# Segment maxima of the attention softmax: one scan each way, one exchange of carries, masked corrections by head

## Chip, cores and metric

The kernel runs on one core of one Trainium2 chip. The metric is the device time of one execution in microseconds (us). The kernel before took 7796.29 us, the median of three runs (7793.39 to 7796.79).

## What is computed

Two graph layers with residuals and layer norms over 6250 nodes and 206250 edges, sorted by destination. All data is float32. The change lies in the softmax of the first layer. For each edge and each of four heads there is a logit `a`; the reference normalises it over all edges with the same destination:

```python
amax = jax.ops.segment_max(a, dst, num_segments=n)
amax = jnp.where(jnp.isfinite(amax), amax, 0.0)
ex = jnp.exp(a - amax[dst])
den = jax.ops.segment_sum(ex, dst, num_segments=n)
alpha = ex / (den[dst] + 1e-16)
```

The kernel computes `ex` for all edges at once and divides by `den` later, in the output stage.

## The kernel before

`gnn` runs its stages one behind the other, each in an `nc.Block()`, at whose end all engines meet: `attention_input` (node norms and tables), `attention_edges` (404 steps of 512 edges, which leaves the logits in `alpha` and the values in DRAM), `segment_softmax` (lines 784 to 894, the stage that the diff touches), `attention_aggregate` (452 steps of one-hot matmuls, lines 907 to 1006), `attention_output`, `conv_edges` (452 steps) and `conv_output`.

`segment_softmax` wants each edge's maximum over its segment, that is, over the run of edges with the same destination. Edges lie in order along partitions: partition p holds edges 1664 p to 1664 p + 1663 (`SCANT` is 1664), so a segment can go on from one partition into the next. The steps, by engine:

- SP loads three shifted copies of the destinations (line 818) and `dcol`, for the next stage (line 819). No one in this stage waits for the latter but SP.
- TensorE transposes the logits into this layout, 52 transposes in 16 groups, four of them for each head (line 827); ScalarE copies each group out of PSUM into `logit` (line 848).
- VectorE compares each destination with its neighbours (line 870) and makes of it a gate, +BIG where the segment goes on and -BIG where it begins (line 872). `whole` says of each partition and direction whether its gates are all open (a reduction, line 873), and `whole4` repeats that by head (line 874).
- VectorE scans, with `state = max(min(state, gate), data)`, so that a running maximum starts anew at each segment (line 882). It does so in two passes for each direction and head: the first with the initial value -BIG, only to get each partition's last value (`ends`, line 886); the carries from partition to partition are then worked out; the second pass scans the same data again with that carry as the initial value. Direction 0 reads `logit` and writes `forward`, direction 1 reads `forward` backwards and writes `backward`, which lies in `alpha`.
- The carries, once for each direction: TensorE transposes `ends` and `whole4` to four rows (lines 832, 833), VectorE copies them (line 888) and scans along the 128 partitions (line 889), TensorE transposes the result back (line 835), VectorE copies it to `first` (line 892). TensorE waits on `ended` and `carried`, VectorE on `swapped` and `returned`.
- VectorE subtracts the maxima from all heads in one instruction (line 894, semaphore `shifted`). ScalarE waits for it, takes the exponential of each head (line 851), and then copies the heads, transposed back by TensorE (line 841), into `alpha` in 16 instructions (line 854).

`link` gives an instruction a semaphore increment and makes VectorE wait for it before it goes on. Instructions on one engine run in the order of the code. The order of the work around the change is given by these semaphores and by the two ends of the block. In the next stage ScalarE reads `alpha` (lines 952 to 961), POOL multiplies (line 943), VectorE makes one-hot rows, multiplies and adds (lines 966 to 991), TensorE sums (line 1003).

Of the kernel before, what the change touches and what calls it, by code (L numbers as in the profile page):

```python
# [21 lines left out]
ALU = mybir.AluOpType  # L22
ACT = mybir.ActivationFunctionType
AX = mybir.AxisListType.X
# [3 lines left out]
P = 128  # L28
NODES = 6250
EDGES = 206250  # L30
CS, CV, H, AS, AV, NB = 64, 32, 4, 16, 8, 16
# [6 lines left out]
SCANT = SCANG * P  # L38
WY = 224
BIG = 1.5e38  # L40
# [53 lines left out]
def wait(eng, sem, value):  # L94

    if not isinstance(value, int) or value > 0:
        eng.wait_ge(sem, value)
# [686 lines left out]
def segment_softmax(nc, g):  # L784

    w, banks, io, alpha = g["w"], g["banks"], g["io"], g["alpha"]
    with ExitStack() as ctx:  # L790
        def sb(name, shape, dt=F32):
            return ctx.enter_context(nc.sbuf_tensor(f"sm_{name}", shape, dt))

        def sem(name):
            return ctx.enter_context(nc.semaphore(f"sm_{name}"))
        logit = sb("logit", [P, H, SCANT])
        forward = sb("forward", [P, H, SCANT])

        backward = alpha[:, :, :].rearrange("p t h -> p (t h)").rearrange("p (h t) -> p h t", h=H)
        dst = [sb(f"dst{i}", [P, SCANT], I32) for i in range(3)]  # L800
        gate = sb("gate", [P, 2, SCANT])
        whole, whole4 = sb("whole", [P, 2]), sb("whole4", [P, 2, H])
        ends = sb("ends", [P, 2, H])
        rows = sb("rows", [H, 2, 2, P])
        carry = sb("carry", [H, 2, P + 2])
        first = sb("first", [P, 2, H])
        loaded, turned, kept, chain, ended, swapped, carried, returned, shifted, exped, back, back_kept = (
            sem(x) for x in ("loaded", "turned", "kept", "chain", "ended", "swapped", "carried", "returned",
                             "shifted", "exped", "back", "back_kept"))
        columns_in = sem("columns_in")  # L810
        groups = [(h, j, min(4, SCANG - 4 * j)) for h in range(H) for j in range(-(-SCANG // 4))]
        by_group = alpha[:, :, :].rearrange("p (q g) h -> p h g q", g=SCANG)

        with nc.Block() as block:
            @block.sync
            def _(sp):
                for i in range(3):
                    sp.dma_start(dst[i][:, :], io["dst3"][i]).then_inc(loaded, 16)
                sp.dma_start(g["dcol"][:, :], io["dcol"]).then_inc(columns_in, 16)
                sp.wait_ge(columns_in, 16)  # L820

            @block.tensor
            def _(pe):
                for n, (h, j, cnt) in enumerate(groups):
                    wait(pe, kept, n - 3)
                    for i in range(cnt):
                        ins = pe.transpose(banks[n % 4][:, P * i:P * i + P], by_group[:, h, 4 * j + i, :], w("ident"))
                    ins.then_inc(turned, 1)
                for d in range(2):

                    pe.wait_ge(ended, d + 1)
                    pe.transpose(banks[4][0:H, 0:P], ends[:, d, :], w("ident"))
                    pe.transpose(banks[4][0:H, P:2 * P], whole4[:, d, :], w("ident")).then_inc(swapped, 1)
                    pe.wait_ge(carried, d + 1)
                    pe.transpose(banks[5][:, 0:H], carry[0:H, d, 2 * d:2 * d + P], w("ident")[0:H, 0:H]).then_inc(returned, 1)
                for n, (h, j, cnt) in enumerate(groups):
                    pe.wait_ge(exped, h + 1)
                    wait(pe, back_kept, n - 3)
                    for i in range(cnt):
                        at = P * (4 * j + i)  # L840
                        ins = pe.transpose(banks[n % 4][:, P * i:P * i + P], logit[:, h, at:at + P], w("ident"))
                    ins.then_inc(back, 1)

            @block.scalar
            def _(act):
                for n, (h, j, cnt) in enumerate(groups):
                    act.wait_ge(turned, n + 1)
                    act.activation(logit[:, h, 512 * j:512 * j + P * cnt], banks[n % 4][:, 0:P * cnt], ACT.Copy).then_inc(kept, 1)
                act.wait_ge(shifted, 1)
                for h in range(H):  # L850
                    act.activation(logit[:, h, :], logit[:, h, :], ACT.Exp).then_inc(exped, 1)
                for n, (h, j, cnt) in enumerate(groups):
                    act.wait_ge(back, n + 1)
                    act.activation(by_group[:, h, 4 * j:4 * j + cnt, :],
                                   banks[n % 4][:, 0:P * cnt].rearrange("p (g q) -> p g q", q=P), ACT.Copy).then_inc(back_kept, 1)

            @block.vector
            def _(dve):
                links = [0]

                def link(ins):

                    links[0] += 1
                    ins.then_inc(chain, 1)
                    dve.wait_ge(chain, links[0])

                dve.memset(carry[:, :, :], -BIG)
                dve.wait_ge(loaded, 48)
                for d in range(2):
                    ins = dve.tensor_tensor(gate[:, d, :], dst[0][:, :], dst[1 + d][:, :], ALU.is_equal)  # L870
                link(ins)
                link(dve.tensor_scalar(gate[:, :, :], gate[:, :, :], 2 * BIG, -BIG, ALU.mult, ALU.add))
                link(dve.tensor_reduce(whole[:, :], gate[:, :, :], AX, ALU.min))
                link(dve.tensor_copy(whole4[:, :, :], whole[:, :].unsqueeze(2).to_broadcast([P, 2, H])))
                dve.wait_ge(kept, len(groups))
                for d, (out, data) in enumerate(((forward, logit), (backward, forward))):
                    def flip(x):
                        return x[:, ::-1] if d else x

                    def scans(initial):  # L880
                        for h in range(H):
                            ins = dve.tensor_tensor_scan(flip(out[:, h, :]), flip(gate[:, d, :]), flip(data[:, h, :]),
                                                         initial(h), ALU.min, ALU.max)
                        return ins
                    link(scans(lambda h: -BIG))
                    dve.tensor_copy(ends[:, d, :], out[:, :, 0 if d else SCANT - 1]).then_inc(ended, 1)
                    dve.wait_ge(swapped, d + 1)
                    link(dve.tensor_copy(rows[:, d, :, :], banks[4][0:H, 0:2 * P].rearrange("p (a q) -> p a q", a=2)))
                    dve.tensor_tensor_scan(flip(carry[:, d, 1:P + 1]), flip(rows[:, d, 1, :]), flip(rows[:, d, 0, :]),
                                           -BIG, ALU.min, ALU.max).then_inc(carried, 1)  # L890
                    dve.wait_ge(returned, d + 1)
                    link(dve.tensor_copy(first[:, d, :], banks[5][:, 0:H]))
                    link(scans(lambda h: first[:, d, h:h + 1]))
                dve.tensor_tensor(logit[:, :, :], logit[:, :, :], backward, ALU.subtract).then_inc(shifted, 1)

def step_loads(sp, at, table, free, loads):
# [658 lines left out]
```

## Time and profile before

| | us |
|---|---|
| median of three runs | 7796.29 |
| the profiled execution's own time | 7796.84 |
| its span, first to last instruction | 7795.0 |
| VectorE busy in it | 7584.8 (97%) |
| TensorE matmul busy | 6866.9 (88%) |
| ScalarE busy | 5297.6 (68%) |
| POOL busy | 5328.5 (68%) |
| softmax stage, first TensorE transpose to last copy into `alpha` | 4507.9 to 4615.7 |

All rows come from one profiled execution, whose times are counted from the start of its span. In rows, PE is TensorE, PEld its weight load, DVE VectorE, ACT ScalarE; L882 is line 882 of the kernel. A row `out<-in partitions x elements` names the tensors of an instruction; an `x4` at the end merges four alike in a row, and the time beside the start is then that of all four. What stands in brackets is the idle time ahead of it on its engine and what ended it. "PEclk" is the granted clock of TensorE as a share of its full speed.

### The profile page before, as it was taken

Reading aid. Unit: us, or ns where it says so; the run is one execution under the profiler, and the core shown is the slowest. Engines: PE = TensorE matmul, PEld = TensorE weight load, DVE = VectorE, ACT = ScalarE, POOL = GpSimd, SP = SyncE. Lnnn points to the kernel's source line nnn. Section 1 sums busy time; section 2 is a strip of 40 time slices with the busy share of each in tenths; the row PEclk is TensorE's granted clock in tenths of the full one; section 3 lists DMA queues with packets and bytes.
Section 4 is the critical chain, followed back from the end, with each engine's and each line's share of the span. In section 5 each row is a group of like instructions: output and inputs, shape, how many; then the busy total and the mean of one; then the engine's idle time right before and its main releaser. Section 6 shows DMA issues by size and latency. Waiting matters only on the chain. (4 is left out here: it accounts for less than half of the span.)

```text
span 7795.0 us, 201142 instructions
## 1 busy us (share of the span) xinstructions
PE 6866.9 (88%) x48227; PEld 5793.5 (74%) x48227; DVE 7584.8 (97%) x16901; ACT 5297.6 (68%) x18642; POOL 5328.5 (68%) x5500
## 2 busy tenths in 40 slices
PE   5999998999999989999999949997999999999998
PEld 4888888888888888888888848886666666666666
DVE  6999999999999999999999979998999999999999
ACT  3666666666666666666666633335888888888886
POOL 4777777777777777777777417773777777777774
PEclk7999999999999999999999979998999999999999
DMA  4444444444444444444444337772333333333332
GB/s 124 113 112 109 108 108 108 108 109 108 109 108 108 108 108 108 109 109 108 108 108 108 87 99 237 236 215 65 94 94 94 94 93 94 94 94 93 94 94 69
DMA packets 873836, 865.73 MB, mean 111 GB/s; under 512 B 472096, under 2 KB 681376, under 8 KB 873248
## 3 DMA queue, kind: packets, MB, share of 16 engines
q0 software_dynamic: 241920, 413.20, 21.6%
q1 hardware_dynamic: 631264, 447.63, 20.6%
q10 hardware_dynamic: 576, 4.01, 0.1%
q8 instruction: 33, 0.54, 0.0%
q14 instruction: 43, 0.35, 0.0%
HBM read 715.80 MB, written 148.44 MB: 111 GB/s over the span
## 5 line engine op out<-in xcount | busy, mean ns | idle before, releaser
L1235 POOL DMA_INDIRECT agg<-tab_conv,ce_idx x1808 | 1785.8, 988 | 652.8 <-issue 549.9
L470 POOL DMA_INDIRECT ae_from_src<-tab_src,ae_idx x1616 | 1531.0, 947 | 817.9 <-issue 515.7
L474 POOL DMA_INDIRECT ae_from_dst<-tab_dst,ae_idx x1616 | 1541.4, 954 | 492.3 <-issue 491.1
L1327 PE MATMUL psum<-ce_prod,ce_plain 128*128 128x384 f32 x3616 | 1550.7, 511 | 4.1 <-ACT ce_prod L1303 4.1
L1303 ACT ACTIVATE ce_prod<-ce_raw,ce_y 128x64 f32<-128x64 f32 x5424 | 1464.8, 333 | 0.0
L1301 ACT ACTIVATE ce_prod<-ce_raw,ce_y 128x160 f32<-128x160 f32 x1808 | 753.0, 416 | 431.6 <-DVE ce_raw L1254 429.2
L1329 PEld LDWEIGHTS psum<-ce_prod,ce_plain 128*128 128x128 f32 x3616 | 687.8, 190 | 479.8 <-issue 1.8
L706 ACT ACTIVATE ae_first_t<-psum 128x512 f32<-128x512 f32 (+1 forms) x1212 | 732.1, 604 | 454.9 <-PE psum L611 454.9
L620 PE MATMUL psum<-pack_sb,ae_second 128*128 128x128 f32 x3232 | 507.3, 279 | 402.6 <-DVE ae_second L572 401.0
L631 PE MATMUL psum<-pack_sb,ae_first_t 128*128 128x200 f32 x3232 | 839.3, 341 | 3.7 <-ACT ae_mapped L719 3.7
L611 PE MATMUL psum<-pack_sb,ae_first 128*128 128x128 f32 (+1 forms) x4848 | 746.7, 277 | 0.0
L620 PEld LDWEIGHTS psum<-pack_sb,ae_second 128*128 128x128 f32 x3232 | 361.6, 144 | 502.1 <-ACT ae_first_t L706 487.5
L943 POOL TENSOR_TENSOR ag_exval<-ag_val,ag_wide 128x384 f32<-128x384 f32 x452 | 438.7, 971 | 386.3 <-DMA ag_val<-h_dram 198.0
L1317 PE MATMUL psum<-pack_sb,agg 64*128 64x224 f32 x3616 | 467.6, 376 | 236.7 <-DVE ce_prod L1291 229.6
L1329 PE MATMUL psum<-ce_prod,ce_plain 128*128 128x96 f32 x3616 | 646.8, 261 | 0.0
L1327 PEld LDWEIGHTS psum<-ce_prod,ce_plain 128*128 128x128 f32 x3616 | 547.1, 191 | 130.2 <-issue 129.1
L1003 PE MATMUL psum<-ag_exval,ag_hot 128*128 128x164 f32 x3616 | 586.3, 313 | 52.4 <-POOL ag_exval L943 35.2
L611 PEld LDWEIGHTS psum<-pack_sb,ae_first 128*128 128x128 f32 (+1 forms) x4848 | 541.1, 142 | 113.0 <-issue 58.8
L1258 DVE TENSOR_TENSOR ce_outer<-agg,ce_y 128x1152 f32<-128x1152 f32 x452 | 610.2, 1350 | 0.0
L1003 PEld LDWEIGHTS psum<-ag_exval,ag_hot 128*128 128x128 f32 x3616 | 514.8, 190 | 123.9 <-issue 65.1
L756 ACT ACTIVATE ae_second<-agg,ae_y_mid 128x192 f32<-128x192 f32 x1616 | 599.4, 449 | 0.0
L632 PEld LDWEIGHTS psum<-pack_sb,ae_first_t 128*128 128x128 f32 x3232 | 587.4, 190 | 0.0
(217 smaller groups left out, 18538.3 us busy)
## 6 DMA issues: line engine op xcount, KB each, us to landing
ag_val<-h_dram SPq DMA_DIRECT2D x452, 320.0 KB, 3.4
h_dram<-ae_hout SPq DMA_DIRECT2D x404, 320.0 KB
agg<-in_query SPq DMA_DIRECT2D x452, 128.0 KB
ae_rin<-in_rin SPq DMA_DIRECT2D x404, 128.0 KB
agg<-tab_conv,ce_idx POOLq DMA_INDIRECT x1808
ae_from_src<-tab_src,ae_idx POOLq DMA_INDIRECT x1616
ae_from_dst<-tab_dst,ae_idx POOLq DMA_INDIRECT x1616
ce_y<-in_ey SPq DMA_DIRECT2D x452, 20.0 KB
```

Source lines behind the costliest of these rows:

```text
L470: pool.indirect_dma_start(from_src[t.slot4][:, k, :], None, g["tab_src"], bass.IndirectOffsetOnAxis(ap=idx[t.slot4][:, k:k + 1], axis=0))\
L474: pool.indirect_dma_start(from_dst[t.slot4][:, k, :], None, g["tab_dst"], bass.IndirectOffsetOnAxis(ap=idx[t.slot4][:, 4 + k:5 + k], axis=0))\
L611: ins = pe.transpose(b_t[(b + 1) % 2][0:rows, P * k:P * k + P], first[t.slot][:, k, lo:lo + rows], w("ident"))
L620: ins = pe.transpose(b_t[b % 2][:, P * k:P * k + P], what, w("ident"))
L631: pe.matmul(b_m[:, i, 0:200], first_t[0][:, edges(2 * half + i)], w("m1_0"), start=True, stop=False)
L706: act.activation(first_t[b][0:rows, :], b_t[(b + 1) % 2][0:rows, :], ACT.Copy).then_inc(kept, 1)
L1003: ins = pe.matmul(banks[t.slot4][:, 0:W], hot[t.slot4][:, k, :], exval[t.slot4][:, k, :], start=(k == 0), stop=(k == 3))
L1235: pool.indirect_dma_start(node[t.slot8][:, k, :], None, g["tab_conv"], bass.IndirectOffsetOnAxis(ap=idx[t.slot8][:, k:k + 1], axis=0))\
L1301: act.activation(prod[t.slot][:, k, 0:160], raw[t.slot][:, k, 0:160], ACT.Identity, scale=y[t.slot8][:, k, 0:1])
L1303: ins = act.activation(prod[t.slot][:, k, 192 + 96 * x:256 + 96 * x], raw[t.slot][:, k, 160:WW], ACT.Identity, scale=y[t.slot8][:, k, x + ...
L1327: pe.matmul(b_a[t.slot4], plain[t.slot4][:, k, :], prod[t.slot][:, k, 96:480], start=(k == 0), stop=False, skip_group_check=True)
L1329: ins = pe.matmul(b_a[t.slot4][:, 96:384].rearrange("p (x c) -> p x c", x=3)[:, :, CS:96], plain[t.slot4][:, k, :], prod[t.slot][:, k, 0:9 ...
```

## The change

In `segment_softmax`, and nowhere else:

- One scan with the initial value -BIG is made in each direction and head; the backward one reads and writes `forward` in place. The second passes are gone, and so is `backward`.
- The gates are scanned too, in both directions, with minimum in both places (`joined`, which lies in the memory of `agg`, free in this stage). `joined` at an edge is open where the segment reaches it from the partition's border. Its last value takes the place of `whole`, so the reduction is gone.
- `ends` of both directions go through one exchange: four transposes into one bank, one copy, two small scans, two transposes back, one copy.
- Then, by head, each edge's maximum is corrected for both directions, `forward = max(min(joined, first), forward)`, two `scalar_tensor_tensor` with a link each, and subtracted from the head's logits.
- `shifted` counts heads, and ScalarE waits for it ahead of each exponential.

```diff
@@ segment_softmax @@
-        backward = alpha[:, :, :].rearrange("p t h -> p (t h)").rearrange("p (h t) -> p h t", h=H)
-        whole, whole4 = sb("whole", [P, 2]), sb("whole4", [P, 2, H])
+        joined = g["agg"][:, :, :].rearrange("p b c -> p (b c)")[:, 0:2 * SCANT].rearrange("p (d t) -> p d t", d=2)
+        whole4 = sb("whole4", [P, 2, H])
...
@@ TensorE @@
+                pe.wait_ge(ended, 1)
                 for d in range(2):
-                    pe.wait_ge(ended, d + 1)
-                    pe.transpose(banks[4][0:H, 0:P], ends[:, d, :], w("ident"))
-                    pe.transpose(banks[4][0:H, P:2 * P], whole4[:, d, :], w("ident")).then_inc(swapped, 1)
-                    pe.wait_ge(carried, d + 1)
-                    pe.transpose(banks[5][:, 0:H], carry[0:H, d, 2 * d:2 * d + P], w("ident")[0:H, 0:H]).then_inc(returned, 1)
+                    pe.transpose(banks[4][0:H, 2 * P * d:2 * P * d + P], ends[:, d, :], w("ident"))
+                    ins = pe.transpose(banks[4][0:H, 2 * P * d + P:2 * P * d + 2 * P], whole4[:, d, :], w("ident"))
+                ins.then_inc(swapped, 1)
+                pe.wait_ge(carried, 1)
+                for d in range(2):
+                    ins = pe.transpose(banks[5][:, H * d:H * d + H], carry[0:H, d, 2 * d:2 * d + P], w("ident")[0:H, 0:H])
+                ins.then_inc(returned, 1)
@@ ScalarE @@
-                act.wait_ge(shifted, 1)
                 for h in range(H):
+                    act.wait_ge(shifted, h + 1)
                     act.activation(logit[:, h, :], logit[:, h, :], ACT.Exp).then_inc(exped, 1)
@@ VectorE @@
-                link(dve.tensor_reduce(whole[:, :], gate[:, :, :], AX, ALU.min))
-                link(dve.tensor_copy(whole4[:, :, :], whole[:, :].unsqueeze(2).to_broadcast([P, 2, H])))
-                dve.wait_ge(kept, len(groups))
-                for d, (out, data) in enumerate(((forward, logit), (backward, forward))):
-                    ...
-                    link(scans(lambda h: -BIG))
-                    dve.tensor_copy(ends[:, d, :], out[:, :, 0 if d else SCANT - 1]).then_inc(ended, 1)
-                    ...
-                    link(scans(lambda h: first[:, d, h:h + 1]))
-                dve.tensor_tensor(logit[:, :, :], logit[:, :, :], backward, ALU.subtract).then_inc(shifted, 1)
+                for d in range(2):
+                    ins = dve.tensor_tensor_scan(flip(joined[:, d, :], d), flip(gate[:, d, :], d), flip(gate[:, d, :], d),
+                                                 BIG, ALU.min, ALU.min)
+                link(ins)
+                for d in range(2):
+                    ins = dve.tensor_copy(whole4[:, d, :], joined[:, d, 0 if d else SCANT - 1:(0 if d else SCANT - 1) + 1]
+                                          .to_broadcast([P, H]))
+                link(ins)
+                for h in range(H):
+                    dve.wait_ge(kept, len(groups) // H * (h + 1))
+                    ins = dve.tensor_tensor_scan(forward[:, h, :], gate[:, 0, :], logit[:, h, :], -BIG, ALU.min, ALU.max)
+                link(ins)
+                link(dve.tensor_copy(ends[:, 0, :], forward[:, :, SCANT - 1]))
+                for h in range(H):
+                    ins = dve.tensor_tensor_scan(forward[:, h, ::-1], gate[:, 1, ::-1], forward[:, h, ::-1], -BIG, ALU.min, ALU.max)
+                link(ins)
+                dve.tensor_copy(ends[:, 1, :], forward[:, :, 0]).then_inc(ended, 1)
+                dve.wait_ge(swapped, 1)
+                link(dve.tensor_copy(rows[:, :, :, :], banks[4][0:H, 0:4 * P].rearrange("p (d a q) -> p d a q", d=2, a=2)))
+                for d in range(2):
+                    ins = dve.tensor_tensor_scan(flip(carry[:, d, 1:P + 1], d), flip(rows[:, d, 1, :], d), flip(rows[:, d, 0, :], d),
+                                                 -BIG, ALU.min, ALU.max)
+                ins.then_inc(carried, 1)
+                dve.wait_ge(returned, 1)
+                link(dve.tensor_copy(first[:, :, :], banks[5][:, 0:2 * H].rearrange("p (d h) -> p d h", d=2)))
+                for h in range(H):
+                    for d in range(2):
+                        link(dve.scalar_tensor_tensor(forward[:, h, :], joined[:, d, :], first[:, d, h:h + 1], forward[:, h, :],
+                                                      ALU.min, ALU.max))
+                    dve.tensor_tensor(logit[:, h, :], logit[:, h, :], forward[:, h, :], ALU.subtract).then_inc(shifted, 1)
```

## Rows read from the trace of the kernel before

**Rows 1.** The page: span, and part 1, busy time, share and instructions of each engine.
```profile
span 7795.0 us, 201142 instructions
PE 6866.9 (88%) x48227; PEld 5793.5 (74%) x48227; DVE 7584.8 (97%) x16901; ACT 5297.6 (68%) x18642; POOL 5328.5 (68%) x5500
```
**Rows 2.** Busy time by stretches: PE, PEld, DVE, ACT, POOL, PEclk, DMA share, GB/s.
```profile
4517.40:4595.90 78.50, 1.98 (x8) 0.61 (x7) 75.95 (x30) 2.15 (x4) 0.00 (x0) 0.51 0.01 2
4595.90:4601.80 5.90, 3.04 (x13) 2.64 (x13) 0.00 (x0) 5.89 (x4) 0.00 (x0) 0.50 0.00 0
4601.80:4616.90 15.10, 8.14 (x39) 5.69 (x39) 0.00 (x0) 13.96 (x18) 0.00 (x0) 0.73 0.00 0
4616.90:4626.00 9.10, 0.00 (x0) 0.00 (x0) 8.22 (x5) 1.96 (x13) 3.35 (x4) 0.50 0.79 246
...
4700.00:4800.00 100.00, 93.65 (x580) 81.75 (x578) 99.57 (x217) 39.70 (x216) 70.82 (x73) 1.00 0.79 237
```
**Rows 3.** Timeline of the stage's end: start us, us, engine line op, tensors, [idle before].
```profile
4595.91 6.03 ACT L851 ACTIVATE sm_logit<-sm_logit 128x1664 f32<-128x1664 f32 x4 [76.29 <-DVE sm_logit L894]
...
4601.84 13.89 ACT L854 ACTIVATE alpha<-psum 128x512 f32<-128x512 f32 x16
```
**Rows 4.** Timeline of the chain's start, same columns.
```profile
4517.43 3.69 DVE L870 TENSOR_TENSOR sm_gate<-sm_dst 128x1664 f32<-128x1664 int32 x2 [9.11 <-DMA sm_dst<-in_dst]
4518.33 1.28 ACT L851 ACT_TABLE_LOAD   x1
...
4523.09 3.62 DVE L873 TENSOR_REDUCE sm_whole<-sm_gate 128x2 f32<-128x3328 f32 x1
...
4526.95 14.17 DVE L882 TENSOR_TENSOR_SCAN sm_forward<-sm_gate,sm_logit 128x1664 f32<-128x1664 f32 x4
```
**Rows 5.** Timeline, 4537 to 4596: last forward scan, exchange, scans, subtraction.
```profile
4537.52 3.60 DVE L882 TENSOR_TENSOR_SCAN sm_forward<-sm_gate,sm_logit 128x1664 f32<-128x1664 f32 x1
4541.15 0.17 DVE L886 COPY sm_ends<-sm_forward 128x4 f32<-128x4 f32 x1
...
4541.38 0.37 PE L832 MATMUL psum<-pack_sb,sm_ends 128*4 128x128 f32 x1 [23.70 <-DVE sm_ends L886]
...
4541.55 0.42 PE L833 MATMUL psum<-pack_sb,sm_whole 128*4 128x128 f32 x1
4542.01 0.41 DVE L888 COPY sm_rows<-psum 4x256 f32<-4x256 f32 x1 [0.68 <-PE psum L833]
4542.45 0.41 DVE L889 TENSOR_TENSOR_SCAN sm_carry<-sm_rows 4x128 f32<-4x128 f32 x1
...
4543.42 14.41 DVE L882 TENSOR_TENSOR_SCAN sm_forward<-sm_gate,sm_first,sm_logit 128x1664 f32<-128x1664 f32 x4
4557.87 14.17 DVE L882 TENSOR_TENSOR_SCAN alpha<-sm_gate,sm_forward 128x1664 f32<-128x1664 f32 x4
...
4574.33 14.41 DVE L882 TENSOR_TENSOR_SCAN alpha<-sm_gate,sm_first,sm_forward 128x1664 f32<-128x1664 f32 x4
4588.78 7.09 DVE L894 TENSOR_TENSOR sm_logit<-sm_logit,alpha 128x6656 f32<-128x6656 f32 x1
```
**Rows 6.** Instructions by line: times ns min/median/max, first and last start us, forms.
```profile
L882 DVE TENSOR_TENSOR_SCAN sm_forward<-sm_gate,sm_first,sm_logit x4: 3659/3659/3685, 4543.4 to 4554.2; 128x1664 f32<-128x1664 f32 x4
...
L870 DVE TENSOR_TENSOR sm_gate<-sm_dst x2: 1886/1889/1892, 4517.4 to 4519.2; 128x1664 f32<-128x1664 int32 x2
...
L496 DVE TENSOR_TENSOR agg<-ae_mapped,agg x404: 678/681/684, 160.2 to 4488.7; 128x512 f32<-128x512 f32 x135
...
L975 DVE SCALAR_TENSOR_TENSOR ag_hot<-psum,block,ag_col x452: 734/749/754, 4624.7 to 5249.0; 128x512 f32<-128x512 f32 x151
...
L287 DVE COPY ai_s_f<-psum x1: 627/627/627, 14.3 to 14.3; 128x452 f32<-128x452 f32 x1
```
**Rows 7.** The same view, two lines with long single instructions.
```profile
L1074 DVE TENSOR_SCALAR ao_mean<-ao_mean x7: 170/170/3286, 5264.9 to 5348.4; 128x7 f32<-128x7 f32 x7
...
L981 DVE TENSOR_TENSOR ag_exval<-ag_val,ag_exval x452: 404/415/1060, 4625.4 to 5249.7; 128x256 f32<-128x256 f32 x151
```

More of the change, by code:

```diff
@@ L872, in _ @@
                 link(dve.tensor_scalar(gate[:, :, :], gate[:, :, :], 2 * BIG, -BIG, ALU.mult, ALU.add))
-                link(dve.tensor_reduce(whole[:, :], gate[:, :, :], AX, ALU.min))
-                link(dve.tensor_copy(whole4[:, :, :], whole[:, :].unsqueeze(2).to_broadcast([P, 2, H])))
-                dve.wait_ge(kept, len(groups))
-                for d, (out, data) in enumerate(((forward, logit), (backward, forward))):
[L877 to L884, printed above, removed]
-                    link(scans(lambda h: -BIG))
-                    dve.tensor_copy(ends[:, d, :], out[:, :, 0 if d else SCANT - 1]).then_inc(ended, 1)
[L887 to L892, printed above, removed]
-                    link(scans(lambda h: first[:, d, h:h + 1]))
@@ L894, in _, with flip @@
-                dve.tensor_tensor(logit[:, :, :], logit[:, :, :], backward, ALU.subtract).then_inc(shifted, 1)
+                def flip(x, d):
+                    return x[:, ::-1] if d else x
+                for d in range(2):
[5 more added lines that the diff above has]
+                                          .to_broadcast([P, H]))
```

## The prediction

> **What bounds the kernel now.** I read the page first: VectorE is busy for 97% of the span, the next engine for 88% [rows 1], so the stages are read one by one. The windows over the softmax come next. From 4517.4 to 4595.9 us VectorE is busy for 75.95 of 78.5 us, while TensorE is busy for 1.98 and ScalarE for 2.15; then VectorE does nothing and ScalarE is busy for 5.89 of 5.9 and 13.96 of 15.1 us [rows 2]. So the stage is a chain: VectorE alone, then ScalarE alone. The waits say the same: ScalarE sat idle for 76.29 us until the VectorE subtraction [rows 3]. Whatever shortens this chain shortens the span, as the aggregation starts behind the block's end, at 4616.9 [rows 2].
>
> The chain in the timeline: comparisons and gate, a reduction of both gates and its copy [rows 4]; four forward scans, the ends, an exchange of the partitions' carries through TensorE, four forward scans again with the carry as initial value; the same backwards [rows 5]; one subtraction over all heads; four exponentials and sixteen copies back on ScalarE [rows 3]. The start is tied to the load of dst, which VectorE waited 9.11 us for, and the 16 copies of the logits were done at 4518.3, where ScalarE loads its next table [rows 4]. Neither moves. No DMA is added, dropped or moved on SP's or POOL's queue.
>
> **Removed from VectorE**, start to start from 4523.09 to 4595.87 (4588.78 + 7.09): reduction and its copy 3.86 (to 4526.95), scans 14.20 (to 4541.15), exchange 2.27 (to 4543.42), scans 14.45, then scans 14.20 and exchange 2.26 (to 4574.33), scans 14.45, subtraction 7.09, together 72.78 us [rows 4, 5].
>
> **Added to VectorE.** Four scans in a row start 3.52 us apart ((4537.52 - 4526.95)/3), one alone takes 3.60, and a linked successor starts 0.03 later [rows 4, 5].
> - Two scans over the gates, in place of the reduction: 3.52 + 3.60 + 0.03 = 7.15. They have the form of the old ones, so the price has both ends at that.
> - Two small copies into whole4: one takes 0.17 [rows 5], two 0.30 with the link.
> - Four forward and four backward scans: 14.20 each as now. Their new waits on the logits were met at 4518.3, so they cost nothing; were the dst load 12 us earlier, they would let the scans start head by head.
> - The first ends copy gets a link: 0.21.
> - One exchange for both directions. It starts as 2.27 now. Two more transposes of 128 columns: they start 0.17 apart, one lasts 0.42 [rows 5]; I take 0.17 each, the start distance, so 0.34 (0.84 at most). The copy of rows has 512 columns for 256: 0.41 grows to about 0.68, as 452 columns from PSUM take 0.627 [rows 6]; +0.27. A second carry scan +0.33 (0.41 less the overlap of 0.08), a second small transpose back +0.11 (0 to 0.26). Together 3.32.
> - Eight corrections (scalar_tensor_tensor, 1664 elements, minimum with the carry, maximum with the scan). No row has this size. From below: a tensor_tensor of 1664 takes 1.889, and of a pair one starts 1.80 behind the other. From above: a scan, which also has two operations and a pointer scalar, takes 3.66. The nearest rows by kind are the scalar_tensor_tensor of 512, median 0.749, beside a tensor_tensor of 512 at 0.681, and the pointer scalar on a scan, 3.659 for 3.60: about 0.065 more, and no second cycle per element [rows 6]. I take 1.889 + 0.064 = 1.953, and 0.035 for the link: 8 x 1.988 = 15.90. Both ends stay for the range: 14.4 and 29.6.
> - Four subtractions of one head: 1.80 for three and 1.89 for the last, 7.29, as the next correction does not wait for them.
>
> Sum: 7.15 + 0.30 + 14.20 + 0.21 + 14.20 + 3.32 + 15.90 + 7.29 = 62.57 us. VectorE's part shrinks by 10.21 us.
>
> **The link.** Rows: unlinked scans start 3.52 apart, a linked instruction 3.60 + 0.03 behind its forerunner, so a link costs about 0.11 us [rows 4, 5]. The Trainium skill (VectorE: DVE Perf Modes, The DRAIN you can't avoid) says that the pipeline empties between any two instructions and a semaphore after each costs nothing extra; this case's rows disagree by that 0.11. By its rule the eight links would be free.
>
> **ScalarE.** The four exponentials now take 5.93 from the subtraction to the first copy (4595.91 to 4601.84), 1.48 each [rows 3]. In the change exponentials 0 to 2 run while VectorE corrects the next head, 2 x 1.99 + 1.80 = 5.78 us per head, which covers 1.57. Only the last stays on the path: 5.93 - 1.48 = 4.45 us saved. If that cover were gone, these 4.45 would be back. The table load stays at 4518.33, ahead of the wait and hidden (1.28 if not) [rows 4]. The copies back keep their order behind the exponentials and their 13.89. TensorE turns head 0 ahead of them and 13 transposes took 3.04 us at a granted clock of 0.50 [rows 2], 0.94 for four, less than ScalarE's pitch near 1.06 for a group ((13.89 less four short ones of 0.3)/12), so it stays ahead even at that clock.
>
> **The sum.** 10.21 + 4.45 = 14.66 us. The profiled execution took 7796.84 (span 7795.0), 0.55 above the median of 7796.29, so the sum gives 7782.2 against its own time and 7781.6 against the median: 0.188% less. About 0.2%, 15.6 us here, is what a measurement of this kernel can tell from no change; that line is at 7780.7. The three runs spread over 3.4 us, so the forecast stands less than one spread from it.
>
> **Rivals.**
> 1. The links are free. The gain is 0.11 x 8 = 0.9 larger: 7780.7, on the line. For it: the 0.11 is read from scans, not from corrections. Against: every linked pair in the chain shows the 0.03 gap and no overlap [rows 4, 5]. Chance 0.04, by that rule.
> 2. Code loading. A first pass through straight-line code shows stalls: a tensor_scalar of 7 elements has a median of 170 ns and a maximum of 3286 [rows 7]. The softmax block is straight-line, with three more VectorE instructions, so such a stall can move onto the path: +3.1, 7784.7, chance 0.09. Or one leaves a path behind: -3.1, 7778.5, chance 0.05. Against both: none shows inside the VectorE chain now.
> 3. The corrections run at the scan's rate, 3.66 + 0.035 each: +13.7, 7795.3. For it, two operations in one pass as in the scan; against it, 0.749 us for 512, where two cycles would need over 1.1. Chance 0.04.
> 4. The change does not do what it says: the exponentials still wait for the last head, or the fourth of them starts late, as ScalarE and VectorE hold each other up at the same buffer. 4.45 back: 7786.1. Against: shifted is counted by head. Chance 0.03.
> 5. Slower. The next stage is bound by VectorE (99.57 of 100 us [rows 2]), and in it the VectorE product L981 has a minimum of 404 ns, a median of 415 and a maximum of 1060 [rows 7], while POOL, busy for 70.82 of 100 us, works on the same tile beside it [rows 2]: their collision depends on how the two loops fall in step, and the change starts them after a different history of TensorE's clock. From 32 ns more in L981's mean (14.66/452) it eats the gain; at 70 ns more it costs 31.6 and gives 7813.2. Against: the barrier ahead of the stage starts all engines together as before, the three runs agree to 0.04%, and TensorE stood at a granted clock of 0.50 before the stage's first matmul anyway [rows 2]. Chance 0.02, and 0.01 for the same to the other side.
>
> **Numbers.** The forecast case has 0.72. Within it, a third ends below 7780.7 (0.24) and two thirds above (0.48), as the line is 0.9 us away and small terms and the runs move it by some 2. Faster: 0.24 + 0.04 + 0.05 + 0.01 = 0.34. Same: 0.48 + 0.09 + 0.04 + 0.03 = 0.64. Slower: 0.02. The predicted time is 7781.6. The range runs from 7777.5 (a stall gone, and 1 for the spread) to 7786.5 (a stall added or the exponentials uncovered); it takes in the small terms' ends and leaves out the scan rate and the slow rhythm, 0.07 together with the case to the other side.
>
> **What would show it.** Right: eight corrections near 1.95 us with 0.03 gaps; gate scans at 3.60; one exchange near 3.3 us between the last backward scan and the first correction; exponentials 0 to 2 inside VectorE's work; the last subtraction's end some 62.6 us behind the gate's tensor_scalar; then 1.5 us, then copies for 13.9. Wrong: a correction of 3.6, a gap of about 3 us in the block, copies back that wait for TensorE, or a slower L981.

## The result and the profile after

The kernel after took 7833.13 us (median of five runs, 7830.86 to 7837.86), the kernel before beside it 7796.79: ratio 1.0047, 95% interval 1.0032 to 1.0061. It is slower by 36 us, where 15 less were forecast. The profiled execution took 7832.76 us.

The page of the kernel after answers to [rows 1]:

```profile
span 7830.9 us, 201145 instructions
PE 6875.2 (88%) x48227; PEld 5798.4 (74%) x48227; DVE 7619.1 (97%) x16904; ACT 5298.4 (68%) x18642; POOL 5296.9 (68%) x5500
```

The windows of the kernel after, columns as in [rows 2]: VectorE's part from the gate's tensor_scalar on, the last exponential, the copies back, and 100 us of the aggregation.

```profile
4516.08:4580.67 64.59, 4.42 (x19) 3.26 (x19) 62.43 (x31) 4.77 (x3) 0.00 (x0) 0.50 0.00 0
4580.67:4582.17 1.50, 0.00 (x0) 0.00 (x0) 0.00 (x0) 1.50 (x2) 0.00 (x0) 0.50 0.00 0
4582.17:4597.20 15.03, 7.36 (x39) 5.09 (x39) 0.00 (x0) 13.91 (x17) 0.00 (x0) 0.84 0.01 1
4700.00:4800.00 100.00, 85.15 (x518) 72.98 (x517) 99.25 (x195) 35.52 (x193) 57.12 (x65) 1.00 0.73 212
```

The last row is the news. VectorE is busy for 99.25 us of the hundred, as before (99.57), but it ends 195 instructions in them where it ended 217 [rows 2]: the same work takes longer per instruction, and a busy share can't show that. POOL does 65 products for 73, and DMA falls from 237 to 212 GB/s, as all of them follow the same steps.

I cut both spans at the same four instructions: the gate's comparison, the first and the last one-hot row, and the first and last of the conv stage's large products.

| stretch (us) | before | after | difference |
|---|---|---|---|
| span's start to the gate's comparison | 4517.4 | 4512.3 | -5.1 |
| gate's comparison to first one-hot row (the change) | 107.3 | 92.7 | -14.6 |
| first to last one-hot row (aggregation) | 624.3 | 672.5 | +48.2 |
| to the conv stage's first product | 129.0 | 132.4 | +3.4 |
| conv stage | 2333.5 | 2334.2 | +0.7 |
| to the span's end | 83.5 | 86.7 | +3.2 |

The differences add up to the +35.9 of the spans, within rounding. The first stretch varies by as much between kernels that have the same code up to there (the padded kernels below stand between 4510.3 and 4519.8), so it is no effect of the change. The same holds for the last three, +7.3 together: from the last one-hot row to the span's end it takes 2546.0 us before and 2553.3 after, 2547.2 in a_same below, which has the change, and 2555.4 in b_gated, which has not.

The timeline of the kernel after, columns as in [rows 3]; it answers to [rows 3 to 5]:

```profile
4516.08 1.89 DVE L874 TENSOR_SCALAR sm_gate<-sm_gate 128x3328 f32<-128x3328 f32 x1
4518.00 7.14 DVE L879 TENSOR_TENSOR_SCAN agg<-sm_gate 128x1664 f32<-128x1664 f32 x2
4525.18 0.24 DVE L883 COPY sm_whole<-agg 128x4 f32<-128x4 f32 x2
4525.45 14.17 DVE L888 TENSOR_TENSOR_SCAN sm_forward<-sm_gate,sm_logit 128x1664 f32<-128x1664 f32 x4
...
4554.06 0.17 DVE L894 COPY sm_ends<-sm_forward 128x4 f32<-128x4 f32 x1
...
4555.34 0.68 DVE L896 COPY sm_rows<-psum 4x512 f32<-4x512 f32 x1 [1.11 <-PE psum L832]
...
4557.45 3.94 DVE L905 SCALAR_TENSOR_TENSOR sm_forward<-agg,sm_first,sm_forward 128x1664 f32<-128x1664 f32 x2
4561.42 1.89 DVE L907 TENSOR_TENSOR sm_logit<-sm_logit,sm_forward 128x1664 f32<-128x1664 f32 x1
...
4563.35 1.59 ACT L853 ACTIVATE sm_logit<-sm_logit 128x1664 f32<-128x1664 f32 x1 [48.86 <-DVE sm_logit L907]
...
4578.75 1.89 DVE L907 TENSOR_TENSOR sm_logit<-sm_logit,sm_forward 128x1664 f32<-128x1664 f32 x1
4580.67 1.59 ACT L853 ACTIVATE sm_logit<-sm_logit 128x1664 f32<-128x1664 f32 x1 [4.18 <-DVE sm_logit L907]
4582.17 13.92 ACT L856 ACTIVATE alpha<-psum 128x512 f32<-128x512 f32 x16
```

The changed stage runs as it was forecast, row by row; from the gate scans to the copies back it takes 64.17 us, where it was 78.75 from the reduction on, whose place they take. The instructions by line, columns as in [rows 6], show where the loss is:

```profile
L905 DVE SCALAR_TENSOR_TENSOR sm_forward<-agg,sm_first,sm_forward x8: 1944/1952/1952, 4557.4 to 4576.8; 128x1664 f32<-128x1664 f32 x8
...
L993 DVE TENSOR_TENSOR ag_exval<-ag_val,ag_exval x452: 402/480/1101, 4605.7 to 5278.3; 128x256 f32<-128x256 f32 x151
...
L1086 DVE TENSOR_SCALAR ao_mean<-ao_mean x7: 170/170/1969, 5294.8 to 5378.5; 128x7 f32<-128x7 f32 x7
```

VectorE's product of the aggregation, L993 here and L981 before, has a median of 480 ns for 415 [rows 7]. The groups by line over the aggregation give its sum and mean (busy us, mean ns | idle before). Before:

```profile
L975 DVE SCALAR_TENSOR_TENSOR ag_hot<-psum,block,ag_col 128x512 f32<-128x512 f32 x452 | 336.9, 745 | 0.6 <-PE psum L1003 0.6
L981 DVE TENSOR_TENSOR ag_exval<-ag_val,ag_exval 128x256 f32<-128x256 f32 x452 | 226.6, 501 | 0.0
```

After:

```profile
L987 DVE SCALAR_TENSOR_TENSOR ag_hot<-psum,block,ag_col 128x512 f32<-128x512 f32 x452 | 335.0, 741 | 6.8 <-PE psum L1015 5.6
L993 DVE TENSOR_TENSOR ag_exval<-ag_val,ag_exval 128x256 f32<-128x256 f32 x452 | 286.6, 634 | 0.0
```

The same 452 products take 60.0 us more; the one-hot rows and the adds take 4.3 us less. Rows of VectorE that follow each other overlap a little, by 10.4 us more in sum than before, and its idle time grows by 3.0 us: 60.0 - 4.3 - 10.4 + 3.0 = 48.3. Code of the aggregation was not touched by the change. What one long product is, the timeline before shows (POOL's product is L943):

```profile
4899.11 0.85 POOL L943 TENSOR_TENSOR ag_exval<-ag_val,ag_wide 128x384 f32<-128x384 f32 x1 [0.18 <-ACT ag_exval L961]
4899.21 1.03 DVE L981 TENSOR_TENSOR ag_exval<-ag_val,ag_exval 128x256 f32<-128x256 f32 x1
```

And after:

```profile
4899.02 0.85 POOL L955 TENSOR_TENSOR ag_exval<-ag_val,ag_wide 128x384 f32<-128x384 f32 x1 [0.53 <-ACT ag_exval L973]
4899.59 0.56 DVE L993 TENSOR_TENSOR ag_exval<-ag_val,ag_exval 128x256 f32<-128x256 f32 x1
```

In the first, POOL is done at 4899.96, 0.75 us after VectorE's start, and VectorE's product lasts 1.03; in the second 0.28 us are left, and it lasts 0.56. A VectorE product that starts inside POOL's lasts what POOL has left and 0.28 us more, where it takes 0.41 alone; so it is in 113 of 120 such products before and in 243 of 259 after. The rest start within 0.03 us of POOL's, or of its end, and take 0.41; in the first of these cases it is POOL's that takes 1.12 us or more, for 0.85. Who comes second is blocked, not slowed in proportion. The Trainium skill (SBUF — State Buffer, SBUF: two separate sides) calls the port pair of VectorE and GpSimd an exclusive lock, which a VectorE operation with two SBUF inputs and a GpSimd operation hold for a whole instruction while "the other fully blocks"; this case's rows agree, with those 0.28 us. The loop is written out for eight steps a pass; such a pass is called a round here. Before, 58 of the 452 products last over 0.6 us, and 52 of them are the same step of a round, its sixth; after, 196 do, and each of the eight steps has 19 to 36 of them. Such a pattern, once the loop has settled into it, is called its rhythm.

So the question is why an untouched loop falls into another rhythm. Two theories. **Place**: the change put three more instructions (769 to 772) ahead of VectorE's loop, and where its code lies in the program sets small stalls in it. **Start**: the loop starts at another moment against DMA, POOL or TensorE's clock, and a rhythm once found stays.

### The profile page after: what moved, and what is told of

It is laid out like the page before. It is cut to its first block and busy times, and to the rows that moved or that the text cites. A ratio compares the mean times of both kernels' runs of the same rounds, so it can differ in the third digit from the quotient of the medians.

```text
span 7830.9 us, 201145 instructions
## 1 busy us (share of the span) xinstructions
PE 6875.2 (88%) x48227; PEld 5798.4 (74%) x48227; DVE 7619.1 (97%) x16904; ACT 5298.4 (68%) x18642; POOL 5296.9 (68%) x5500
## 5 line engine op out<-in xcount | busy, mean ns | idle before, releaser
L955 POOL TENSOR_TENSOR ag_exval<-ag_val,ag_wide 128x384 f32<-128x384 f32 x452 | 406.8, 900 | 450.6 <-ACT ag_exval L973 267.6
```

## The experiments

Every kernel was timed beside the kernel before, at 7796.8 to 7799.5 us. "Ahead" is the count of VectorE's instructions in the program ahead of the aggregation's first (each counts once, also in a loop; semaphore waits are left out, as their number does not change), "aggregation" the time from the first to the last one-hot row of the profiled execution.

| kernel | ahead | aggregation us | mean product ns | median us | ratio to before, 95% |
|---|---|---|---|---|---|
| before | 769 | 624.3 | 501 | 7796.79 | |
| after | 772 | 672.5 | 634 | 7833.13 | 1.0032 to 1.0061 |
| b_pad1 | 770 | 623.4 | 503 | 7800.68 | 0.9994 to 1.0013 |
| b_pad2 | 771 | 675.3 | 640 | 7849.39 | 1.0046 to 1.0080 |
| b_pad3 | 772 | 677.7 | 646 | 7852.17 | 1.0059 to 1.0092 |
| b_pad6 | 775 | 672.1 | 634 | 7849.60 | 1.0045 to 1.0078 |
| a_pad5 | 777 | 675.5 | 647 | 7837.25 | 1.0037 to 1.0071 |
| b_pad16 | 785 | 622.3 | 460 | 7797.43 | 0.9990 to 1.0009 |
| b_phase | 769 | 624.2 | 501 | 7794.89 | 0.9988 to 1.0007 |
| a_phase | 772 | 673.9 | 639 | 7836.50 | 1.0035 to 1.0068 |
| a_same | as before | 624.3 | 503 | 7782.84 | 0.9969 to 0.9988 |
| b_gated | 769 | 624.0 | 416 | 7800.42 | 0.9992 to 1.0011 |
| a_gated | 772 | 624.0 | 416 | 7784.83 | 0.9974 to 0.9993 |
| a_late | as before | 623.6 | 500 | 7791.55 (one run) | |

### Place against start: b_pad3, a_pad5, b_phase, a_phase

The kernel before with three memsets of 8 columns (b_pad3), the kernel after with five more (a_pad5); they run while VectorE waits for the load of dst. `forward` is written over later.

```
                 dve.memset(carry[:, :, :], -BIG)
+                dve.memset(forward[:, 0, 0:8], 0.0)
+                dve.memset(forward[:, 0, 8:16], 0.0)
+                dve.memset(forward[:, 0, 16:24], 0.0)
                 dve.wait_ge(loaded, 48)
```

> The kernel before with three tiny VectorE memsets of 8 elements added in the softmax block while VectorE waits for the load of dst, so that every later VectorE instruction lies three places further on, as it does in the changed kernel, and nothing else differs. Theory A (the place of VectorE's loop code decides how the loops of the aggregation fall in step): first to last one-hot row of the aggregation grows from 624.3 to about 672 us, the mean of its product L981 from 501 to about 634 ns, total about 7845. Theory B (the way in which the loops start, by TensorE's clock and the order of the first steps, decides): aggregation 624, total 7793 to 7804.

> The changed kernel with five tiny VectorE memsets of 8 elements added in the same hidden place, so that later VectorE code lies eight places behind where it lay before the change. Theory A: the aggregation changes from 672.5 us, and comes back to about 624 (total about 7785) if the place counts by eights. Theory B: it stays near 672, total 7831 to 7838.

The two phase kernels change no count, only when the loop starts: the copy ahead of it has 512 columns for 128.

```
-                dve.tensor_copy(iota, w("iota")).then_inc(zeroed, 1)
+                dve.tensor_copy(banks[4][:, 0:512], g["pack"][:, PLACE["iota"][1]:PLACE["iota"][1] + 512]).then_inc(zeroed, 1)
```

> The kernel before with the copy of iota into PSUM at the head of the aggregation made over 512 columns for 128, so VectorE enters its loop about 0.4 us later against the other engines; no instruction is added or moved. Theory A: the aggregation stays at 624 us, total about 7797. Theory B: it can fall into the other rhythm, 640 to 690 us, total 7810 to 7860.

> The changed kernel with the same longer copy of iota, no instruction added or moved. Theory A: the aggregation stays at 672 us, total about 7833. Theory B: it can change, down to 624 and a total of 7785 at best.

The three memsets alone, with none of the change, make the kernel before some 54 us slower (aggregation +53.4), more than the change itself does. VectorE's loop, started 0.4 us later, changes nothing on either side: 624.2 and 673.9 us. Place holds; of start, this one shift was tried, and the clock at the loop's start does not sort the kernels either: over the first 20 us of the aggregation, in which it rises from 0.50 to 1.00, the granted clock is 0.81 in the mean before, 0.86 in b_pad1 and 0.89 in b_pad16, all fast, and 0.86 after and 0.87 in b_pad3, both slow. a_pad5 did not come back (7837.25 us), so the place does not count by eights. The timeline of b_pad3 shows how one collision leads to the next (other rows of these engines left out):

```profile
4989.69 0.85 POOL L946 TENSOR_TENSOR ag_exval<-ag_val,ag_wide 128x384 f32<-128x384 f32 x1 [0.75 <-ACT ag_exval L964]
4990.05 0.78 DVE L984 TENSOR_TENSOR ag_exval<-ag_val,ag_exval 128x256 f32<-128x256 f32 x1
...
4990.98 0.24 ACT L962 ACTIVATE ag_wide<-alpha 128x48 f32 x1 [0.37 <-DVE ag_exval L984]
...
4991.41 0.85 POOL L946 TENSOR_TENSOR ag_exval<-ag_val,ag_wide 128x384 f32<-128x384 f32 x1 [0.86 <-ACT ag_exval L964]
4991.65 0.90 DVE L984 TENSOR_TENSOR ag_exval<-ag_val,ag_exval 128x256 f32<-128x256 f32 x1
```

VectorE's product, held up to 4990.83, releases ScalarE's copy at 4990.98, ScalarE releases POOL at 4991.41, and POOL has so started again 0.24 us ahead of VectorE's next product: a closed chain through three engines, at 1.6 to 1.7 us for such a step (the mean of all of b_pad3's steps is 1.50, that of before 1.38).

### The change with the loop at its old place: a_same

Compares, whole4's copies and the iota copy are written so that VectorE's loop starts where it started before; one tile holds the three dst loads, and ScalarE makes iota. The rest of the change stays.

```
-                for d in range(2):
-                    ins = dve.tensor_tensor(gate[:, d, :], dst[0][:, :], dst[1 + d][:, :], ALU.is_equal)
-                link(ins)
+                link(dve.tensor_tensor(gate[:, :, :], dst[:, 0:1, :].to_broadcast([P, 2, SCANT]), dst[:, 1:3, :], ALU.is_equal))
...
-                dve.tensor_copy(iota, w("iota")).then_inc(zeroed, 1)
...
+                act.activation(iota, w("iota"), ACT.Copy).then_inc(zeroed, 1)
```

> The changed kernel with three VectorE instructions saved ahead of the aggregation's loop (both gates compared in one instruction, whole4 copied in one, and iota copied to PSUM by ScalarE), so that VectorE's loop code lies where it lay in the kernel before; the scans, the exchange, the corrections and the exponentials are as in the change. Theory A (the place of the loop code alone makes the loss): aggregation back from 672.5 to about 624 us, the mean of VectorE's product near 501 ns, softmax still about 14.6 us shorter, total about 7783. Theory C (something in the changed softmax, its buffers or its end, also upsets the aggregation): it stays above 640, total above 7800.

It took 7782.84 us (ten runs, 7777.81 to 7787.05), 16.1 less than the 7798.90 of the kernel before beside it, where the forecast has 14.7 less for the change. The aggregation is back at 624.3 us and the change's stretch takes 92.4, 0.3 less than in the kernel after, as instructions were merged. What the forecast added up for the stage was right, and it was not the whole.

### Taking the collisions away: a_gated, b_gated

POOL's product also waits for VectorE's one-hot row, so that it starts behind VectorE's own product.

```
                     pool.wait_ge(ex_done, t.n + 1)
+                    pool.wait_ge(hot_done, t.n + 1)
                     pool.tensor_tensor(exval[t.slot4]
...
```

> The changed kernel with one wait more in the aggregation: POOL's product of a step also waits for VectorE's one-hot row of the same step, so that it starts behind VectorE's product has started and ends ahead of the next one. Theory A with its mechanism (VectorE's product stands still while POOL's runs, and the loss is these waits): VectorE's product stays near 410 ns in nearly all steps, aggregation 556 (1.23 us a step, VectorE bound) to 590 us, total 7720 to 7755. If long products have another cause, they stay and the total is 7833 or more.

> The kernel before with the same wait. Theory A with its mechanism: no long products either, aggregation 556 to 600 us (its loop code takes about 0.07 us more in a step than that of the change), total 7730 to 7775, and the softmax change is then worth its 14.6 us between this kernel and the changed one with the wait.

The instructions of a_gated by line:

```profile
L994 DVE TENSOR_TENSOR ag_exval<-ag_val,ag_exval x452: 411/415/427, 4605.7 to 5229.7; 128x256 f32<-128x256 f32 x151
L956 POOL TENSOR_TENSOR ag_exval<-ag_val,ag_wide x452: 860/898/906, 4605.9 to 5230.0; 128x384 f32<-128x384 f32 x151
```

No product is longer than 427 ns, and the aggregation takes 624.0 us at both places. That shows the collisions to be how the place costs its 48 to 53 us. The expected gain over 624, down to 556 to 600, did not come: without collisions a step takes 1.297 us, and each round of eight adds, in the mean, 0.39 at the loop's branch, 0.17 in its first step and 0.11 once more: 8 x 1.297 + 0.67 = 11.05, and 56.5 rounds are 624. Between the two kernels, 7800.42 and 7784.83, lie 15.6 us: that is the change, with the rhythm held the same; 14.6 of it is the change's stretch (107.3 and 92.7).

These two kernels also make the place visible. Timeline of b_gated, fifth step of a round, and its sixth for comparison:

```profile
4908.97 0.42 DVE L982 TENSOR_TENSOR ag_exval<-ag_val,ag_exval 128x256 f32<-128x256 f32 x1
4909.44 0.33 DVE L992 TENSOR_TENSOR agg<-agg,psum 128x164 f32 x1
4909.71 0.75 DVE L976 SCALAR_TENSOR_TENSOR ag_hot<-psum,block,ag_col 128x512 f32<-128x512 f32 x1
4910.38 0.42 DVE L982 TENSOR_TENSOR ag_exval<-ag_val,ag_exval 128x256 f32<-128x256 f32 x1
4910.73 0.33 DVE L992 TENSOR_TENSOR agg<-agg,psum 128x164 f32 x1
```

Timeline of a_gated, third and fourth step:

```profile
4909.34 0.33 DVE L1004 TENSOR_TENSOR agg<-agg,psum 128x164 f32 x1
4909.61 0.75 DVE L988 SCALAR_TENSOR_TENSOR ag_hot<-psum,block,ag_col 128x512 f32<-128x512 f32 x1
...
4910.63 0.33 DVE L1004 TENSOR_TENSOR agg<-agg,psum 128x164 f32 x1
4911.02 0.75 DVE L988 SCALAR_TENSOR_TENSOR ag_hot<-psum,block,ag_col 128x512 f32<-128x512 f32 x1
```

At 769 the add of the fifth step starts 0.47 us behind its product, where 0.35 is usual. At 772 that place is quiet, and the one-hot row behind the fourth add starts 0.39 behind it, where 0.27 is usual. Over the 52 full rounds of each profile, the medians of the 24 gaps of a round differ between the two kernels at these two places alone. Three instructions more ahead, and the stall sits two rows earlier in the loop: it goes with a place in the program, and not with a step of the loop.

### Where the edge lies: b_pad1, b_pad2, b_pad6, b_pad16

The same memsets, one, two, six and sixteen of them.

> The kernel before with one tiny hidden VectorE memset, so that its loop code lies one place further on. Theory A says only that the aggregation may differ from 624 us; if the place counts by single instructions it is near 672 to 678 (total near 7850), if it counts by larger pieces of code it is near 624 (total near 7797).

> The kernel before with two small memsets, so 771 VectorE instructions stand ahead of the aggregation's. Place decides with an edge between 770 and 772: this run says on which side 771 lies. If the loop costs more with every instruction that it moves, the aggregation takes some 640 us, between 624 and 678; if there are only two rhythms it takes 624 or 673 to 678 and nothing between. I expect one of the two, rather the 624 (7797 in all).

> Six small memsets, 775 instructions ahead. If the place counts only as before or past an edge at 770 to 772, the aggregation takes 673 to 678 us and the whole some 7850. If the rhythm comes back within a few instructions (772 and 777 slow, 775 not), it takes 624.

> Sixteen small memsets, 785 instructions ahead: the same place as 769 if the effect repeats every 16 instructions (or 8, 4, 2, which 770, 772 and 777 leave in part). Repeating every 16: aggregation 624 us, whole 7797 to 7800. Only the side of an edge: 673 to 678 us and some 7850.

There are two levels and nothing between: 769, 770 and 785 give 622 to 624 us, 771, 772, 775 and 777 give 672 to 678. My guess for 771 was wrong. It is no one-sided edge either, as 785 is back. Going by the stage's time alone, a repeat of 16 instructions would fit all seven places. The stall itself says otherwise. It can be seen in these traces too: VectorE's next row starts 0.02 to 0.09 us behind the end of the last, where rows mostly overlap. In 53 rounds of each profile, single rounds left out:

| ahead | where the stall shows | in rounds | aggregation us |
|---|---|---|---|
| 769 (before), 770 (b_pad1) | fifth product to fifth add | 51, 50 | 624.3, 623.4 |
| 771 (b_pad2), 772 (b_pad3, after) | fourth add to fifth one-hot row | 18, 17, 16 | 675.3, 677.7, 672.5 |
| 775 (b_pad6), 777 (a_pad5) | fourth product to fourth add | 16, 16 | 672.1, 675.5 |
| 785 (b_pad16) | third add to fourth one-hot row | 53 | 622.3 |

With more instructions ahead it sits earlier in the loop, as far as rows can tell, and at 785 it is not back where it was at 769. VectorE in a round of b_pad16:

```profile
4909.34 0.31 DVE L1007 TENSOR_TENSOR agg<-agg,psum 128x164 f32 x1
4909.69 0.75 DVE L991 SCALAR_TENSOR_TENSOR ag_hot<-psum,block,ag_col 128x512 f32<-128x512 f32 x1
...
4910.71 0.33 DVE L1007 TENSOR_TENSOR agg<-agg,psum 128x164 f32 x1
4910.98 0.75 DVE L991 SCALAR_TENSOR_TENSOR ag_hot<-psum,block,ag_col 128x512 f32<-128x512 f32 x1
```

The third add starts at 4909.34 and the one-hot row 0.35 us behind it, where the fourth's is 0.27 behind. So 785 is a new place that happens to be good. Its rhythm is another too: its mean product is 460 ns, not 501, and its long products are the first step of the round (52 of 55), not the sixth, at nearly the same stage time.

### What the exponentials by head give: a_late

```
                 for h in range(H):
-                    act.wait_ge(shifted, h + 1)
+                    act.wait_ge(shifted, H)
```

This is on top of a_same.

> The kernel after with the loop at its old place (as in the run before of that kind), and ScalarE waits for all four subtractions before its first exponential. It prices what the exponentials' overlap gives. Theory: three of the four exponentials, 1.58 us each, come behind the last subtraction instead of beside the corrections, so the copies back start 4.5 to 4.8 us later (at about 68.8 us instead of 64.2 from the gate's start), the aggregation stays at 624 us and the whole grows by the same 4.7 us. Rival: the corrections and subtractions run faster without ScalarE beside them, and less than 4 us are lost.

The end of ScalarE's chain in a_late's timeline:

```profile
4582.70 6.03 ACT L853 ACTIVATE sm_logit<-sm_logit 128x1664 f32<-128x1664 f32 x4 [66.65 <-DVE sm_logit L903]
...
4588.64 13.90 ACT L856 ACTIVATE alpha<-psum 128x512 f32<-128x512 f32 x16
```

From the gate scans (4520.11) to the copies back it takes 68.53 us, in a_same 64.10: 4.43 us, against 4.45 in the prediction and 4.5 to 4.8 in the expectation of this run. VectorE's corrections still take 3.93 a pair, so ScalarE beside them does not slow them. This kernel has one run, and a_same's ten spread over 9.2 us, so its total can't tell 4.4 us; the profile does.

## Why the prediction was wrong

**What held.** The chain as the bound of the stage, and its terms, from the gate scans' start on:

| term | forecast | measured |
|---|---|---|
| two gate scans | 7.15 | 7.18 |
| copies into whole4 | 0.30 | 0.27 |
| forward scans; backward scans | 14.20 each | 14.20 each |
| exchange | 3.32 | 3.39 |
| eight corrections | 15.90 | 15.87 |
| four subtractions | 7.29 | 7.35 |
| VectorE's part, with 0.21 for the ends' link | 62.57 | 62.67 |
| last exponential | 1.48 | 1.50 |
| saved, VectorE and ScalarE together | 14.66 | 14.58 |

Rival 1 (free links) is refuted: a pair of corrections takes 3.94 us and its successor starts 0.03 later, with no overlap, while the correction behind an unlinked subtraction of 1.89 us starts 1.81 us behind that one's start. The Trainium skill's rule (VectorE: DVE Perf Modes, The DRAIN you can't avoid) doesn't hold in this chain; the forecast did not lean on it. Rival 3 is refuted by 1952 ns a correction, rival 4 by the exponentials at 4563.35 and on. Rival 2, code loading, did not show in the block: the tensor_scalar's one long instance is 1969 ns after for 3286 before [rows 7], a stage later.

**The step that failed** is the sum's last one: that what the stage saves is what the kernel saves, because the next stage stays as it is. Rival 5 named the place, the product L981, and the collision with POOL, and gave it 0.02. Three things were wrong in it.

- Its cause. I tied it to "a different history of TensorE's clock". Three added instructions are enough, with the softmax as it was (b_pad3), and with the changed softmax the loss is gone once the loop lies at its old place (a_same); a start moved by 0.4 us changes nothing (b_phase, a_phase). The count stood in the prediction, under rival 2 ("three more VectorE instructions"), and I let it matter only within the straight-line block, not for the loop behind it.
- Its price. I took 32 to 70 ns in the mean product; it was 133 ns (501 to 634), and the stage took 48.2 us more for the 31.6 of that rival.
- Its chance. The points against it (barrier, agreement of the three runs, clock at 0.50) speak to the start alone. That the runs agree shows that one program falls into one rhythm, and says nothing about another program. The maximum of 1060 against a median of 415 [rows 7] had shown that the stage stands on a collision already.

**What stays open.** Why a place of the stall makes this choice of rhythm. Shown are the 0.12 us stall that moves with the place, and that without collisions the place costs nothing. That this stall is what tips the rhythm is argued, not shown: in b_pad1 and b_pad3 the first twelve products last the same within 0.02 us; the thirteenth takes 0.42 us in b_pad1 and 1.04 in b_pad3, and only the fourteenth is long in b_pad1, at 0.88. The Trainium skill (Runtime: NRT & Kernel Launch, Instruction fetch mechanics) has each engine fetch its instructions in order, in blocks of 256, and names taken branches as what breaks it; no run here moved the loop by 256, so none shows whether the stall's place is the end of such a block. That 785 is fast again does not speak against it, as the stall has moved on there and not come back. Apart from one instruction more on ScalarE in a_same, only VectorE's code was moved; POOL's and ScalarE's places were not tried.

## What to carry to other kernels

When an edit changes how many instructions an engine has, every loop behind it moves, and a loop in which two engines contend may change its rhythm: here +48 us from three instructions, three times the edit's own worth. Which number of instructions is a good one can't be told ahead here: 1 or 16 more were, and 2, 3, 6 and 8 were not. Before judging such an edit, time the kernel before with as many small instructions added, or compare both at the same place; judged by its total alone, a sound change worth 15 us would have been thrown away. Look in the profile for a line whose maximum is far above its median while another engine works on the same tile: there the next stage's time is not yet a constant, and a wait that orders the two (here no slower than the good rhythm) makes it one.

## What the runs showed of the hardware

- VectorE's product of two SBUF operands that starts inside POOL's product ends 0.28 us behind POOL's end, where it takes 0.41 alone. With VectorE's first, POOL's instance takes 1.09 us (at 4893.93 before, beside VectorE's at 4893.90), 0.85 alone.
- The loop with 769, 770 or 785 VectorE instructions ahead takes 622 to 624 us for 452 steps, at 771, 772, 775 or 777 672 to 678 us.
- At the loop's branch the one-hot row starts 0.69 us behind the add in b_gated, where 0.27 is usual, and at one more place of the loop, which moves with the code, there is a stall of 0.12 us. With more instructions ahead that place lies earlier in the loop or stays, and never comes back, over the seven counts from 769 to 785.
